# Layer 2 of a four-layer recurrent kernel: the q and k rows of later heads are read back in three places instead of one

**Trace summary.** How to read it: one execution, slowest core, us unless ns; L and a number is a source line. 1 busy time by engine, 2 the same in 40 slices (tenths; PEclk the granted TensorE clock), 3 DMA queues, 4 the chain that set the end, 5 groups by cost and what they waited for, 6 DMA issues and landing times. The chain is left out here.

```text
span 566.9 us, 8429 instructions; the slowest of 8 cores (554.7 to 566.9 us)
## 1 busy us (share of the span) xinstructions
PE 488.6 (86%) x2916; PEld 343.4 (61%) x2916; DVE 313.2 (55%) x800; ACT 274.6 (48%) x659; POOL 72.0 (13%) x138
## 2 busy tenths in 40 slices
PE   3899999999997998747368888798978999999996
PEld 2476667766965897525245555565734576676665
DVE  1689989988574665462144464365332667740205
ACT  3457676776555666322244455455426421244540
POOL 1123442423210311250000000000010000000000
PEclk9999999999998999777677999899986999999999
DMA  5949000000018000197979999999407540000000
GB/s 127 244 98 314 20 2 20 19 20 19 20 31 249 2 1 1 36 226 155 181 139 228 223 210 234 203 203 242 124 23 231 134 71 2 0 5 1 0 1 19
DMA packets 66711, 57.80 MB, mean 102 GB/s; under 512 B 6927, under 2 KB 62395, under 8 KB 66363
## 3 DMA queue, kind: packets, MB, share of 16 engines
q1 hardware_dynamic: 66446, 57.25, 43.8%
q0 software_dynamic: 192, 0.01, 0.0%
q10 hardware_dynamic: 32, 0.01, 0.0%
HBM read 34.91 MB, written 22.28 MB: 101 GB/s over the span
## 5 line engine op out<-in xcount | busy, mean ns | idle before, releaser
L1856 PE MATMUL c_pY<-c_probT,c_vz 128*64 128x128 f32 x320 | 51.8, 296 | 15.3 <-ACT c_probT L1741 15.2
L1734 ACT ACTIVATE c_prob<-c_pS,c_low 128x128 f32<-128x128 f32 (+1 forms) x64 | 34.0, 531 | 62.7 <-DVE c_low L1638 62.5
L1856 PEld LDWEIGHTS c_pY<-c_probT,c_vz 128*64 128x64 f32 x320 | 35.6, 144 | 27.0 <-ACT c_probT L1741 17.9
L1638 DVE CUSTOM_DVE_ANT_0 c_pS<-c_pS,c_rel 128x128 f32<-128x128 f32 (+1 forms) x32 | 11.2, 377 | 62.6 <-DMA c_rel<-rel_dram 49.6
L2216 ACT ACTIVATE d_hid<-d_pX 128x512 f32<-128x512 f32 x32 | 18.9, 599 | 44.0 <-PE d_pX L2284 44.0
L2335 PE MATMUL d_pY<-d_probT,d_vz 128*128 128x512 f32 (+3 forms) x128 | 37.8, 439 | 0.0
L2233 ACT ACTIVATE d_probT<-d_pX 128x512 f32<-128x512 f32 (+1 forms) x48 | 21.8, 526 | 24.2 <-PE d_pX L2328 24.2
L2295 PE MATMUL d_pX<-d_wdown,d_hid 128*128 128x128 f32 x256 | 33.3, 279 | 0.0
L2284 PE MATMUL d_pX<-d_xnT,wup 128*128 128x512 f32 x64 | 31.7, 608 | 0.3 <-ACT d_hid L2216 0.3
L2295 PEld LDWEIGHTS d_pX<-d_wdown,d_hid 128*128 128x128 f32 x256 | 30.6, 192 | 1.9 <-issue 1.0
L2335 PEld LDWEIGHTS d_pY<-d_probT,d_vz 128*128 128x128 f32 x128 | 23.0, 190 | 12.9 <-issue 7.6
(11 more groups left out here) (444 smaller groups left out, 1173.9 us busy)
## 6 DMA issues: line engine op xcount, KB each, us to landing
c_rel<-rel_dram SPq DMA_DIRECT2D x16, 512.0 KB, 8.5
band_dram<-c_prob SPq DMA_DIRECT2D x16, 512.0 KB, 10.6
rel_dram<-c_by_place SPq DMA_DIRECT2D x16, 256.0 KB, 8.1
c_band<-band_dram SPq DMA_DIRECT2D x16, 256.0 KB, 8.5
x_all<-x SPq DMA_DIRECT2D x8, 256.0 KB, 6.2
rel_dram<-a_zeros SPq DMA_DIRECT2D x4, 512.0 KB, 6.8
band_dram<-a_zeros SPq DMA_DIRECT2D x4, 512.0 KB, 7.3
ln_rows<-a_ln SPq DMA_DIRECT2D x8, 256.0 KB, 2.3
```

The source lines that it names most:

```text
L1734: act.activation(prob[:, h % 3, at_prob(n):at_prob(n) + k_of(n)], pS[:, n % SB, 0:k_of(n)], ACT.Exp, bias=low[:, n:n + 1], scale=-1.0, acc ...
L1856: last = pe.matmul(pY[half_rows(h), t * P:(t + 1) * P], vz[:, u, h, :], probT[:, n % 3, u * P:(u + 1) * P], start=False, stop=True, skip_g ...
```

**Timings so far.**

- time, median of 3 runs: 568.83 us (567.53 to 570.35)
- profiled execution, its own time: 569.18 us
- span of its slowest core (core 2): 566.9 us
- spans of all cores: 554.7 to 566.9 us
- PE, DVE, ACT busy, share of the span: 86%, 55%, 48%
- layer 2's first and last DMA issue: 234.4 us, 396.1 us
- DMA busy share in 40 slices, tenths: `5949000000018000197979999999407540000000`
- DMA rate over the span: 102 GB/s

**Computes.**

```python
rel = jnp.tril(idx[:, None] - idx[None, :])
rk = embk[rel]
rv = embv[rel]
att = jnp.einsum('bhtd,bhsd->bhts', q, k) * scale + jnp.einsum('bhtd,tsd->bhts', q, rk)
att = jax.nn.softmax(jnp.where(causal, att, -jnp.inf), axis=-1)
y = jnp.einsum('bhts,bhsd->bhtd', att, v) + jnp.einsum('bhts,tsd->bhtd', att, rv)
return y.transpose(0, 2, 1, 3).reshape(B, T, C) @ w_proj
```

**Change tried.** SyncE's queue no longer issues the six loads of chunks 1 to 3 (q and k, 192 KB each) in one run between `send_rel(1)` and `send_rel(2)`. In the loop over k it now issues the two loads of chunk 1 at k = 2, of chunk 2 at k = 6 and of chunk 3 at k = 10, in each case right after `read_rel(k - 1)` and ahead of `send_band(k - 3)` and `read_band(k - 4)`. The number and the sizes of all transfers, the semaphores and what every engine computes are the same.

```diff
                 load_terms(sp, ks, k_dram, 0, terms_read[0])
                 read_rel(0)
                 send_rel(1)
-                for c in range(1, CHUNKS):
-                    load_terms(sp, qs, q_dram, c, terms_read[c])
-                    load_terms(sp, ks, k_dram, c, terms_read[c])
                 for k in range(2, HN + LEAD + 2):
                     if 0 <= k - 4 < len(weights3):
                         dst, src = weights3[k - 4]
@@
                         send_rel(k)
                     if k <= HN:
                         read_rel(k - 1)
+                    if k % CHUNK == 2 and k // CHUNK + 1 < CHUNKS:
+                        load_terms(sp, qs, q_dram, k // CHUNK + 1, terms_read[k // CHUNK + 1])
+                        load_terms(sp, ks, k_dram, k // CHUNK + 1, terms_read[k // CHUNK + 1])
                     if 0 <= k - LEAD - 1 < HN:
                         send_band(k - LEAD - 1)
                     if 0 <= k - LEAD - 2 < HN:
                         read_band(k - LEAD - 2)
```

**Estimate beforehand.** The prediction took SyncE's DMA queue, not an engine, to bound the kernel at layer 2's start: 6.8 us won less 3 to 3.5 returned, about 4 us, layer 3 following unchanged, giving 564.7 us, range 560.5 to 568.3.

**After the run.** Run time went up by 0.7%.

The change made the kernel slower: 1.007 of the time before (95% interval 1.0043 to 1.0098), medians 572.63 us against 567.63 us over 20 runs each. The forecast was 564.7 us with a range of 560.5 to 568.3. The ratio and its interval leave out executions in a slower state, in which cores show a lower granted clock; the medians are over all 20.

What follows compares the result with a forecast made beforehand.

Steps and rivals of the forecast that it cites:

- The gain: Start of layer 2: taking the six loads, 1.18 MB, out from between head 1's write and read saves 6.8 us at 173 GB/s.
- Head 2's read: Start of layer 2: this read, issued at 284.41 us before, should move up by at least as much, 6.8 us.
- The cost: Later heads, paced by transfers: chunks 2 and 3 lengthen heads 6 and 10, some 3 us; chunk 1 returns perhaps 0.5 us.
- most of 1.8 us for each pair: Heads 6 and 10: two loads, 0.39 MB, take 1.8 us at 214 GB/s, and each head lengthens by most of that.
- the prediction's own remark: Whole stage bound by DMA bytes: 5.4 us return, about 1.4 us remain, no change; chance 0.31 of within half a per cent.
- The prediction's way to a slower time: Chunks 2 and 3 land late, stop TensorE 3 to 4 us each and delay band transfers: about 571 us; chance of slower 0.07.

**Why the prediction was wrong.**

**The main cause.** The loads of chunks 2 and 3, four transfers of 192 KB, now run between heads 4 and 10, where the 16 DMA engines are already full, and they lengthen that stretch by the time of their bytes, some 3.5 us, and a little more. Mean of eight cores, from VectorE's first step of head 4 to that of head 10: 48.1 us before, 52.5 us after, 51.5 us after on a second chip; 46.6 us with all six loads behind head 1's read, 47.0 us with the change but without those four loads. Without them the changed kernel ran at 0.9924 of the time before, with them at 1.006 to 1.007. What clearing the start of them won is less: 3.1 us of the 41.0 us from the issue of head 0's read to VectorE's first step of head 4.

**The gain was mis-sized: 6.8 us forecast, 3.1 us measured.** The prediction held that the six loads stand between head 1's write and its read and fill the engines from 280 to 284 us, and divided all their 1.18 MB by the 173 GB/s of that stretch. In the queue they stand behind the write. With the loads gone the write took as long: on core 2 the read was issued at 276.08 us where it had been at 276.14 us, though in the last 5 us of the wait the engines moved 52 GB/s instead of 152. Why the write takes that long was not isolated, but it was not for the loads' bytes. Most of these had moved in that wait; 0.41 MB were left on core 2 when the read was issued, by estimate 2.4 us at 173 GB/s, and head 1 began 2.2 us earlier without them. From 280 to 284 us no packet of a load began: the engines were at head 1's own read and the next heads' writes. On the mean of the cores head 0's read took 5.5 us instead of 7.0, head 1's 7.2 instead of 9.6. The Trainium skill says under "DMA: Bandwidth & Descriptors", section "Queues, rings and completion order", that on each DMA engine descriptors are consumed in ring order. Head 1's write, whose landing hardly moved when its followers were taken away, agrees (8.0 us after, 8.4 us before); that head 0's read, also issued ahead of the loads, became 1.5 us faster does not follow from it. Moving chunk 1 alone won nothing that shows: with chunks 2 and 3 left out in both kernels, the start took 35.6 us with chunk 1 ahead of head 1's read and 36.1 us with it behind.

**Head 2's read did move up, nearly as forecast, and that helped little.** It was issued 6.1 us earlier on core 2 (at least 6.8 us forecast), but took 10.2 us instead of 5.4 us (means of the cores), as it now shared the engines with head 1's read and chunk 1. On core 2 head 2 began 0.2 us earlier; on the mean of the cores 2.1 us, counted from the issue of head 0's read.

**The cost was of the right kind and too small: 3 to 3.5 us forecast, 4.4 us measured.** The step "most of 1.8 us for each pair" assumed that part of a pair hides in gaps. No saving shows: 0.79 MB at the 217 to 222 GB/s of core 2 in that stretch take 3.5 to 3.6 us, and the stretch grew by more. So the prediction's own remark that a stage bound by bytes would give 5.4 of the 6.8 us back was the better guide, with this correction: bytes cost their full time there, while at the start they cost less, since head 1's read waited for its own write, which landed no sooner without them. Taking the four loads out of the kernel before won 0.4% (interval 0 to 0.8%), 2.3 us. Taking them out of the changed kernel won more: 1.4% across chips, and 0.8%, 4.5 us, on one chip, from the kernel that has them behind the band transfers.

**The rivals.** The prediction's way to a slower time, about 571 us, was that the late loads stop TensorE and delay the band transfers. That 571 us lies near the measured time is luck. TensorE waits for chunk 2 or 3 on no core. Its waits for band rows did grow, from 6.4 to 8.1 us over layer 2 (means), but that is at most a small part of the loss: with the loads behind the band transfers these waits fell to 4.7 us, and the kernel ran at 1.004, beside 1.006 for the change on the same chip.

A rival that the prediction does not name is TensorE's clock, which was lower in most of the stretches that held the loads. Over the cores of all eight traces, where the mean granted clock from head 4 to head 10 was 0.94 to 0.98, the stretch took 51.9 us with the four loads in it (16 cores) and 47.8 us without (9 cores); below 0.94 it took 51.8 us (15) and 48.7 us (8). So at a like clock 3 to 4 us go with the loads. The rest, of the order of 1 us, may be the clock's; whether the loads are what lowered it was not isolated.

**What stays open.** The traces of before and after account for 4.4 less 3.1 us and 0.6 us in heads 10 to 15, some 2 us; the runs show 3.4 to 4 us. (The spans of these two executions hide it, since the one after had issued head 0's read 1.4 us sooner, 263.8 instead of 265.2 us on the mean of the cores.) On the second chip the mean of the cores' spans rose by 2.2 us (554.8 to 557.1), which agrees; the rest is that the slowest core stood 6.7 us over the mean instead of 5.4 us. Why the cores spread wider was not isolated; on a third chip the unchanged kernel's slowest core stood 6.2 us over its mean.

**What to carry to other kernels.**

Before moving a transfer off a busy place, ask what the new place has left: in the stretch here with a DMA share of about 1, a load cost at least its bytes divided by the rate there, whoever waits for it. At the old place count the bytes that still have to move when the waited-for transfer is issued (here 0.41 of 1.18 MB), not all that are issued before it, and look in the trace at what moves in the stretch that is to be emptied. A transfer that runs while the path waits for something else to land cost less than its bytes here (2.3 us, where 0.79 MB were expected to take 4.1 to 4.5 us), so a load without urgency is better there than between steps that the DMA engines pace.

**What the runs showed that was not expected.**

A 256 KB write of skewed rows took 8.0 us to land with the loads behind it gone, 8.4 us with them; a median over the whole layer was 8.1 us before and after. On core 2 it took 9.9 us although the DMA engines were only half busy in the second half of that time. On core 2 the granted clock fell to 0.85 on average from head 4 to head 10 after the change, from 1.00 before, so TensorE spent part of the stretch at the lower of its two levels (1.2 instead of 2.4 GHz). On the mean of the cores it was 0.94 after and 0.96 before, and core 2's TensorE was busy 43.3 us of the stretch instead of 41.9 us. The clock does not order the cores, though: on core 1 it rose from 0.96 to 1.00, and the stretch still grew from 46.3 to 52.4 us.
